# A graph layer with a mixture of experts on one core: the order of the static program from a model with more times, eight routings for twelve, one run of visits at a part's end, and zero fills in pieces

### Which function is being tuned?

```python
xn = layernorm(x)
# 1. edges: gather rows by src, weigh, sum by dst, multiply by a 256x256 weight
gnn = segment_sum(xn[src] * edge_weight[:, None], dst) @ gnn_weight
# 2. linear attention over all nodes (8 heads of 64)
q, k, v = split(xn @ Wqkv.T);  k, v = inst_norm(k), inst_norm(v)      # per head
mix = ((q @ (k.T @ v)) / n) @ Wout.T + bout
x = x + gnn + mix
# 3. mixture of 16 experts, the best 2 for each row
y = layernorm(x)
vals, idx = top_k(y @ gate_w + gate_b, 2);  w = softmax(vals)
moe = sum_k w_k * (relu(y @ w1[idx_k] + b1[idx_k]) @ w2[idx_k] + b2[idx_k])
x = x + layernorm(y + moe) * gamma + beta
```

### What does the change do?

The sizes: eight routings in place of twelve; at a part's end one run that is always worked (its last eight visits with a test each around the products) and one run for all that is left; the zero fills of the slot tables in pieces of 19 tiles, one every fourth `kv`.

```diff
-SUB = (0, 6, 12, 16, 20, 24, 28, 32, 36, 40, 44, 47, NT)
+SUB = (0, 8, 16, 24, 30, 36, 42, 47, NT)
-MOSTLY, FIRST_RUN, RUN = 8, 2, 4
+MOSTLY, SURELY, MAYBE = 8, 4, 4
 ...
-                first = mostly + 2 * MOSTLY - seen - FIRST_RUN
+                first = min(n, mostly + 2 * MOSTLY - seen + MAYBE)
                 out.append((s, at, first, False))
-                for i in range(first, n, RUN):
-                    out.append((s, at + i, min(RUN, n - i), True))
+                if first < n:
+                    out.append((s, at + first, n - first, True))
 ...
+SURE_OF = [n - MAYBE - SURELY if ends_part(s) else n for s, n in ...]   # visits of the run that is always worked
 ...
+ZERO_TILES, ZERO_EVERY = 19, 4
 ...  where_taken
-            if not leave:
+            if not ends_part(s) or g < FIRST_OF[s] + SURE_OF[s]:
                 work()
                 return
 ...  kv, on ScalarE
-                if q % 4 == 2 and q // 4 < NPART:
-                    zero_rows(xs[q // 4][:, :], XROWS[q // 4])
-                if q % 4 == 0 and q // 4 < NPART:
-                    surely = -(-2 * ROWS_OF[q // 4] // TS) * TS
-                    zero_rows(ys[q // 4][surely:, :], XROWS[q // 4] - surely)
+                if q % ZERO_EVERY == 0 and q // ZERO_EVERY < len(ZEROED):
+                    zero_rows(*ZEROED[q // ZERO_EVERY])
```

```diff
-LAG, BEHIND = 6.0, 8.0
+RANK_PE, SLOTS_DVE, LINE_DVE, TOP_DVE = 0.7, 8.5, 4.5, 5.0
+LAG, EDGE_SPARE, BEHIND, SPARE, LANDS = 6.0, 1.0, 9.0, 2.0, 4.0
 ...  plan
+    def landing(b, k):
+        return landed + sum(GATHER * BT + sum(transfers(w) for w in pool[i]) for i in range(b, k))
+
+    def send(s, b, done):
+        k = b + 1
+        while k < NB and landing(b, k) < done + SPARE:
+            k += 1
+        sent[s] = min(k, NB)
+        at = max(done, landing(b, k) if k < NB else 0.0)
+        pool[sent[s]].append(("scatter", s))
+        not_before[s] = at + sum(transfers(w) for w in pool[sent[s]]) + LANDS
 ...
-        if routes and (hurry or now >= routes[0][2]):
+        if routes and now >= routes[0][2]:
 ...
-                sent[s] = min(b + 2 - (not tiles), NB)
-                pool[sent[s]].append(("scatter", s))
+                send(s, b, now + SLOTS_DVE)
 ...
-        if gate_due(b, hurry):
+        if gates and now >= gates[0][1]:
 ...
-                routes.extend([("rank", s, now + 4.0), ("slots", s, now + 8.0)])
+                s, at = SUB.index(GROUPS[g][1]) - 1, now + cost + TOP_DVE
+                routes.extend([("rank", s, at), ("slots", s, at), ("line", s, at + SLOTS_DVE - 1.0)])
                 if VISITS_OF[s]:
-                    routes.append(("list", s, now + 14.0))
+                    routes.append(("list", s, at + SLOTS_DVE + LINE_DVE))
 ...
-                now += one(work, b, True)
-            if now == before:
-                break
+                then = next_time()
+                if then is None or then > landing(b, b + 1) - EDGE_SPARE:
+                    break
+                now = then
```

More of the change, by code:

```diff
@@ L99 @@
 FIRST_OF = [sum(VISITS_OF[:s]) for s in range(NSUB + 1)]
+SURE_OF = [n - MAYBE - SURELY if ends_part(s) else n for s, n in [(s, sum(n for t, _, n, o in RUNS if t == s and not o)) for s in range(NSUB)]]
 PART_END = [sum(n for s, _, n, _ in RUNS if SUB_PART[s] <= p) for p in range(NPART)]
@@ L134, in plan @@
     kvs, mixes, gates, routes = list(range(NT)), list(range(len(GROUPS))), [], []
-    tiles, ready, mixed_at, over, sent = [], {}, {}, {}, {}
+    tiles, not_before, sent, over = [], {}, {}, {}
     fins, opened = list(range(len(FIN))), []
[L137 to L146, removed]
@@ L148, in one, with transfers @@
-    def one(work, b, hurry):
-        if routes and (hurry or now >= routes[0][2]):
+    now, landed, last = 0.0, 0.0, NSUB - 1
+    def transfers(w):
+        a, b = (SUB[w[1]], SUB[w[1] + 1]) if w[0] == "scatter" else FIN[w[1]]
+        return 2 * (b - a) * SCATTER
+    def landing(b, k):
[8 more added lines that the diff above has]
+        not_before[s] = at + sum(transfers(w) for w in pool[sent[s]]) + LANDS
@@ L151, in one, with chain @@
+    def chain(work, b):
+        if routes and now >= routes[0][2]:
             what, s, _ = routes.pop(0)
             work.append((what, s))
-            if what == "slots":
-                sent[s] = min(b + 2 - (not tiles), NB)
-                pool[sent[s]].append(("scatter", s))
+            if what == "slots" and b < NB:
+                send(s, b, now + SLOTS_DVE)
             if what == "list":
-                ready[s] = sent[s] + 1
+                not_before[s] = max(not_before.get(s, 0.0), now + 3.0)
@@ L158, in one @@
                 tiles.extend((r, j) for r, run in enumerate(RUNS) if run[0] == s for j in range(run[2]))
-            return 0.5
-        if gate_due(b, hurry):
-            g = gates.pop(0)
+            return RANK_PE if what in ("rank", "list") else 0.01
+        if gates and now >= gates[0][1]:
+            g = gates.pop(0)[0]
             work.append(("gate", g))
+            cost = GATE_PE * (GROUPS[g][1] - GROUPS[g][0])
             if GROUPS[g][1] in SUB:
-                s = SUB.index(GROUPS[g][1]) - 1
-                routes.extend([("rank", s, now + 4.0), ("slots", s, now + 8.0)])
+                s, at = SUB.index(GROUPS[g][1]) - 1, now + cost + TOP_DVE
+                if routes:
+                    at = max(at, routes[-1][2] + 4.0)
+                routes.extend([("rank", s, at), ("slots", s, at), ("line", s, at + SLOTS_DVE - 1.0)])
@@ L166, in one @@
                 if VISITS_OF[s]:
-                    routes.append(("list", s, now + 14.0))
-            return GATE_PE * (GROUPS[g][1] - GROUPS[g][0])
+                    routes.append(("list", s, at + SLOTS_DVE + LINE_DVE))
+            return cost
         if mixes and complete(GROUPS[mixes[0]][1] - 1) <= b and len(gates) < 3:
             g = mixes.pop(0)
-            gates.append(g)
+            cost = MIX_PE * (GROUPS[g][1] - GROUPS[g][0])
+            gates.append((g, now + cost + BEHIND))
@@ L172, in one @@
             work.append(("mix", g))
-            mixed_at[g] = now + MIX_PE
-            return MIX_PE * (GROUPS[g][1] - GROUPS[g][0])
+            return cost
         return 0.0
     def expert(work, b):
-        if not tiles or ready[RUNS[tiles[0][0]][0]] > b:
+        if not tiles:
+            return 0.0
+        s, g0, n, leave = RUNS[tiles[0][0]]
+        if b < sent.get(s, NB + 1) or now < not_before[s]:
             return 0.0
@@ L181, in expert @@
         work.append(("moe", r, j))
-        s, g0, n, leave = RUNS[r]
         if g0 + j + 1 == PART_END[SUB_PART[s]]:
@@ L185, in expert, with next_time @@
         return LEFT_PE if leave else TAKEN_PE
+    def next_time():
+        times = [routes[0][2]] if routes else []
+        times += [gates[0][1]] if gates else []
+        times += [not_before[RUNS[tiles[0][0]][0]]] if tiles else []
+        return min([t for t in times if t > now], default=None)
     free_from = [0] * EB
+    edges_at = [0.0, 0.0]
     for b in range(NB):
-        landed += GATHER * BT
+        landed = max(landed, edges_at[b]) + GATHER * BT
         now = max(now, landed) + EDGES_PE
-        until = landed + GATHER * BT + pool_time(b) + LAG
+        edges_at.append(now)
         work = slots[b]
@@ L202, in plan @@
                 free_from[buffer] = b + 5
-        while now < until:
+        while now < landing(b, b + 1) + LAG:
             before = now
@@ L214, in plan @@
                 now += MID_PE
-            now += one(work, b, False)
+            now += chain(work, b)
             now += expert(work, b)
             if now == before:
-                now += one(work, b, True)
-            if now == before:
-                break
+                then = next_time()
+                if then is None or then > landing(b, b + 1) - EDGE_SPARE:
+                    break
+                now = then
         work += [("fin2", f) for f, at in opened if at == b]
[L222 to L226, removed]
-        before = now
[L228 to L242, removed]
+        landed += sum(transfers(w) for w in pool[b])
+    tail, end = slots[NB], pool[NB]
+    waiting, closing, moved = [], [], 0
+    while mixes or gates or routes or tiles or fins or waiting or closing:
+        before = now
+        if routes and routes[0][0] == "slots" and now >= routes[0][2]:
+            s = routes[0][1]
+            end.append(("scatter", s))
+            sent[s] = NB
+            landed = max(landed, now + SLOTS_DVE) + transfers(end[-1])
+            not_before[s] = landed + LANDS
+        now += chain(tail, NB)
+        now += expert(tail, NB)
         if closing:
@@ L247, in plan @@
             tail.append(("fin1", waiting.pop(0)[0]))
-        while fins and len(waiting) < 4 and PART[FIN[fins[0]][0]] in over and (last in rows_at or len(waiting) < 2):
+        hurried = last not in sent and (len(waiting) > 1 or any(r[0] == "slots" and now > r[2] - 6.0 for r in routes))
```

(28 more changed lines are left out.)

### What does the profiler show before the change?

The page is one execution under the profiler, slowest core; times in us unless marked ns, Lnnn a source line. Parts: engine busy times, 40 slices in busy tenths (PEclk is TensorE's granted clock), DMA queues, the critical chain, the costliest instruction groups (busy, mean ns, idle before and its releaser), DMA issues. The chain is left out here.

```text
span 1724.1 us, 24521 instructions
## 1 busy us (share of the span) xinstructions
PE 1101.5 (64%) x6818; PEld 833.3 (48%) x6818; DVE 672.2 (39%) x2592; ACT 440.4 (26%) x1161; POOL 1004.8 (58%) x1090
## 2 busy tenths in 40 slices
PE   0349999887547787782844828548877185748740
PEld 0125555455435576571733717337765173637630
DVE  7325555443553314223241332412342424255448
ACT  4014434331222223230311303113322031313210
POOL 3555777777475647765657567576763672253306
PEclk9989999998768899795966959669989587769975
DMA  9598333333254697675736657278975572569934
GB/s 335 144 378 291 105 106 104 106 104 101 65 190 159 194 330 271 229 254 174 249 116 220 199 174 269 76 233 312 334 249 176 180 265 85 189 212 337 375 127 137
DMA packets 161742, 351.53 MB, mean 204 GB/s; under 512 B 25440, under 2 KB 98144, under 8 KB 161472
## 3 DMA queue, kind: packets, MB, share of 16 engines
q1 hardware_dynamic: 72544, 176.52, 29.4%
q0 software_dynamic: 49296, 134.68, 24.9%
q10 hardware_dynamic: 39760, 38.67, 6.5%
HBM read 285.42 MB, written 64.36 MB: 203 GB/s over the span
## 5 line engine op out<-in xcount | busy, mean ns | idle before, releaser
L772 POOL DMA_INDIRECT ring<-normed_rows,src_sb x831 | 796.8, 959 | 385.0 <-issue 286.0
L1505 PE MATMUL ps<-room 128*128 128x128 f32 x1888 | 259.3, 296 | 35.3 <-DMA room<-in_w1b 23.8
L1505 PEld LDWEIGHTS ps<-room 128*128 128x128 f32 x1888 | 247.4, 211 | 43.5 <-issue 35.2
L1304 DVE TENSOR_TENSOR desk<-ps,room 128x256 f32<-128x256 f32 x121 | 51.4, 425 | 510.4 <-PE ps L1518 502.7
L1518 PE MATMUL ps<-room 128*128 128x256 f32 x944 | 228.9, 386 | 8.3 <-issue 7.3
L1373 PE MATMUL ps<-ring,S 128*32 128x256 f32 x1680 | 127.1, 444 | 148.2 <-issue 121.5
L750 POOL DMA_INDIRECT rows_by_slot<-X,slot_i x98 | 97.4, 994 | 181.2 <-DVEq L1228 154.4
L1518 PEld LDWEIGHTS ps<-room 128*128 128x128 f32 x944 | 174.2, 195 | 33.0 <-issue 12.2
L887 ACT ACTIVATE room<-ps,room 128x128 f32<-128x128 f32 x472 | 134.9, 368 | 202.6 <-PE ps L1505 202.6
L1400 PE MATMUL ps<-room,tT 128*128 128x512 f32 x392 | 182.3, 609 | 0.9 <-issue 0.8
L1390 PE MATMUL ps<-ident,X 128*128 128x128 f32 x294 | 74.2, 341 | 139.3 <-ACT X L846 83.5
(11 more groups left out here) (209 smaller groups left out, 1370.7 us busy)
## 6 DMA issues: line engine op xcount, KB each, us to landing
room<-in_w2b SPq DMA_DIRECT2D x116, 640.0 KB
room<-in_w1b SPq DMA_DIRECT2D x116, 514.0 KB, 5.2
room<-rows_by_slot SPq DMA_DIRECT2D x121, 128.0 KB, 5.0
results_by_slot<-desk ACTq DMA_DIRECT2D x121, 128.0 KB
ring<-normed_rows,src_sb POOLq DMA_INDIRECT x831
rows_by_slot<-desk ACTq DMA_DIRECT2D x1, 11648.0 KB, 42.6
normed_rows<-X SPq DMA_DIRECT2D x7, 896.0 KB, 8.1
result<-ring SPq DMA_DIRECT2D x47, 128.0 KB, 2.5
```

The lines of the kernel that those rows point to most:

```text
L772: pool.indirect_dma_start(out=ring[:, b % 2 * BT + m, :], out_offset=None, in_=table, in_offset=bass.IndirectOffsetOnAxis(ap=src_sb[:, b * ...
L1505: mm = pe.matmul(hps[:, f * TS:(f + 1) * TS], w1_sb[g % WB][:, k * F + f * P:k * F + (f + 1) * P], xgT[g % 2][:, k, :], start=(k == 0), st ...
```

### How long did it take before?

| | |
|---|---|
| median of 3 runs | 1725.34 us (1722.55 to 1731.49) |
| profiled execution, its own time | 1725.87 us |
| its span | 1724.1 us |
| TensorE busy | 1101.5 us (64%), mean granted clock 0.834 of full speed |
| VectorE busy | 672.2 us (39%) |
| ScalarE busy | 440.4 us (26%) |
| GpSimd busy | 1004.8 us (58%), x1090 |
| DMA | 351.53 MB, mean 204 GB/s |

### What did the forecast say?

The prediction took POOL's one queue to bound the kernel up to about 1430 us; its terms, 54 + 12 - 10 + 10 = 66 us less, gave 1660 us, between 1595 and 1715 us, with a chance of 0.83 for faster by over 0.5%.

### Faster or slower?

The edit saved 8.8% of the run time.

The changed kernel takes 1575.53 us (median of 9 runs, 1563.02 to 1579.12) against 1725.66 us for the kernel before (10 runs, 1718.68 to 1736.13): a ratio of 0.912, 95% interval 0.909 to 0.915, or some 150 us less. The profiled execution took 1573.21 us, with a span of 1571.5 us.

A forecast was written before the change was run, and what follows sets the result against it.

The forecast's parts named there:

- the sum of 66 us: Whole kernel: 54 less from scatters, 12 less from zero fills, 10 more of ring waits, 10 less in the tail.
- The bound: Up to about 1430 us POOL's one queue sets the time, a gather every 1.25 us; every other wait moves all later batches.
- Scatter waits: POOL's scatters waiting for VectorE's slots, outside the tail: of 89 us some 35 remain, 54 us less.
- Zero fills: DMA saturated from 80 to 130 us costs 20 gathers, 25 us; in pieces half, so 12 us less.
- Ring waits: POOL's gathers waiting for TensorE to leave the ring: of 99 us none go, about 10 us more come.
- The tail: Behind the last gather: similar last routings, fewer weight loads, some empty visits more; 10 us shorter.
- The strongest way to the other side: Model's times under real ones, larger routings bunch visits, ring waits grow by 90 us instead of 10: 1740 us.

The follow-up runs named there:

- a second kernel: The changed kernel with the four whole zero fills of the kernel before: 1607.22 us, ratio to before 0.927.

### Why the prediction found the side but too small a gain

The mechanism, waits in POOL's queue, was right; what failed were terms of the sum of 66 us. It had no term for a pick that held the gathers for 25 us, it took the scatters' gain 20 us too small, it let TensorE keep half of what the zero fills cost, and it added 10 us of waits for the ring where 4 went.

**The main cause of the measured outcome: waits left the one queue of POOL that feeds everything up to the last gather.** The last gather ended at 1291.1 us for 1428.4, 137 of the 153 us by which the span is shorter; scatters that waited for slots made up 74.5 us of it. The changed kernel with each scatter put one batch earlier in POOL's queue, and nothing else changed, took 1665 us for 1576: its scatter and ring waits grew by 90 us and the last gather came 90 us later. The place of the scatters, given the new order, is the largest single part.

**The bound was named rightly.** POOL issues a gather every 1.25 us when nothing holds it. In all eight kernels its operations up to the last gather took 1152 to 1163 us at that pace; the rest of the time from the first gather to the last is waits. What the forecast said beyond this, that every such wait moves all that follows, held in the new order: 90 us of waits put back moved the last gather by 90 us, and the whole fills put back moved it by 31. In the old order it didn't: with 63 us of scatter waits and the pick's 25 taken out there, the last gather came 36 us sooner, since 59 us came again as waits for the ring.

**Scatter waits: forecast 54 us less, measured 74.5.** It was assumed that 35 of 89 us would remain; 15.0 remained, in two places. This term was mis-sized: the old order put a scatter one or two batches on by count, while the new one compares the end of the slots with the end of each batch's issue, and the model's times were good enough for that. It is the placing and not the number of routings: the changed kernel with twelve routings left 22.5 us, the kernel before with eight 83.7. The two waits in the tail were left out of the sum; they still stand there, with 20.3 and 27.7 us for 25.5 and 39.5.

**Zero fills: forecast 12 us less, half of what they cost; measured 25, all of it.** The step that failed is that a TensorE busy 98.8 of the 100 us behind the fills would keep the other half: with the fills in pieces it doesn't stand during them (busy 49.9 of the 50 us from 80 to 130 us, for 27.1 before), so its work moves ahead with POOL's. The sum also had this cost in two places: POOL's 25.1 us here are the longest of the 99 us of ring waits, of which it said that none would go. Gather number 277, at the end of the `kv` stage, starts at 406 us for 431, and with the whole fills put back alone at 431 again, with a time of 1607 us. The mechanism was only half seen, too. Beside the DMA's load it was ScalarE that stood. In the kernel before (timelines of ScalarE, TensorE and POOL: start, us, operation, idle before):

```profile
91.59 0.56 ACTq L801 DMA_DIRECT2D rows_by_slot<-desk  x1
102.71 27.21 ACTq L801 DMA_DIRECT2D results_by_slot<-desk  x1
...
130.01 0.37 ACT L798 COPY tT<-ps 128x256 f32<-128x256 f32 x1 [26.70 <-issue]
...
130.44 0.69 PE L1390 MATMUL ps<-ident,X 128*128 128x128 f32 x2 [23.23 <-ACT tT L798]
...
140.86 1.19 POOL L772 DMA_INDIRECT ring<-normed_rows,src_sb  x1 [25.14 <-PE ps L1373]
```

TensorE waited 23.23 us for that copy and POOL 25.14 us for the ring. With the fills in pieces each of the ten issues took 0.54 to 0.65 us. The Trainium skill, "DMA: Bandwidth & Descriptors", section "Issuing engines are not separate DMA queues", calls the time to start a DMA usually small relative to the DMA itself; the issue of 0.56 us above, of a fill that took 42.6 us to land, agrees; the one of 27.21 us, of a fill that landed 38.7 us after the issue began, doesn't.

**The early pick was overlooked.** One pick between two batches of the kernel before waited 25.3 us for the last results of part 0, in the body and not in the tail; in the new order no pick stands ahead of the last gather. The forecast had no term for it. No run puts this pick back alone, so its worth rests on the timeline; eight routings alone in the kernel before already brought its wait down to 4.5 us. With it go four picks and four scatters fewer in the body, about 10 us, which stand behind the last gather now.

**Ring waits: forecast 10 us more; measured 4 less, beside the wait at the zero fills.** The thought, that a faster POOL meets a fuller TensorE, isn't wrong in itself: with the scatters put one batch later in the old order, and the early pick taken out, ring waits rose by 59 us and ate most of the 63 that the scatters gave back, for a time of 1674 us. What the forecast missed is that the new order of TensorE's steps and the eight routings keep this from happening. Letting the plan take steps ahead of their time again costs 23 us of ring waits (1605 us); twelve routings in place of eight cost 40 (1604 us). In the changed kernel TensorE waits 30.8 us for lists, where it waited 107.0 (what waits, for whom; us in total, times, longest):

```profile
PE ps L1486 <- DVEq L1270: 107.0, 10, 11.4
```

```profile
PE ps L1510 <- DVEq L1294: 30.8, 4, 12.5
```

**The tail: forecast 10 us less, measured 15.3.** The size was about right, the reason wasn't shown: the eight routings with their fewer weight loads don't shorten the tail (296 us before and 310 with eight routings alone; 280 in the changed kernel and 262 with twelve). The two scatter waits in it are 17 us shorter together; what the single run of visits does there wasn't separated.

**The strongest way to the other side** was that the model's times lie under the real ones and the ring's waits grow by more than the scatters give back. The first half didn't happen in the new order, where 15 us of scatter waits were left; the second half is nearly what the old order did with later scatters.

Together the misses are 20 us of scatters, 25 of the pick with 10 of operations moved, 13 of zero fills and 14 of ring waits, and 5 of the tail: 87 us on top of the 66 that were forecast, or the 153 of the spans.

**The rival, less work by eight routings,** is a part, not the main one. Eight routings alone in the kernel before gave 1684 us (2.7% less), and the changed kernel with twelve gave 1604 us (7.3% less than before). The parts overlap: undone one at a time, by the ratios, the scatters' place is worth some 96 us, TensorE's order (with the three scatters that it moves one batch earlier) 32, the eight routings 26 and the fills in pieces 26, together 180 and so more than the whole 152. The single run at a part's end and the separate lining up were not tried by themselves; what they bring stays open.

### What carries over to other kernels?

In a static program with one queue that feeds all others, add up the waits in that queue, one by one, as far as its last feeding operation: their sum is the most that an order can win there. Moving the waiting step back is only half of the cure: the engine next in line must have its own steps placed at the time when their inputs are there, or the wait turns up again under another name (59 of 63 us here). Large fills on the queue of an engine that also computes are best cut and spread, even where their bytes stay the same; which of the two counts here, the cutting or the spreading, wasn't separated.

### What did the runs show of the hardware?

The issue of a fill on ScalarE's queue took 0.54 to 0.66 us, but one held the engine for 27.21 us (25.94 in a second kernel), and ScalarE's copies stood behind it. It came 11 us behind the issue of a fill of 11648 KB, which took 42.6 us to land (41.6 in the second kernel). The same fills in ten pieces of at most 2432 KB, 20 to 27 us apart, held it nowhere.
